# First cms chunk by plain products, first modifier chunk in seven banks with the attention half first

### Which function is being tuned?

```python
attn = softmax((x @ Wq) @ (x @ Wk).T * 512**-0.5)
attn_out = (attn @ (x @ Wv)) @ Wp + bp
cms = gelu(attn_out @ cW1 + cb1) @ cW2 + cb2 + one_hot(code)          # 512 -> 2048 -> 512
mod = gelu(concat([attn_out, cms]) @ mW1 + mb1) @ mW2 + mb2           # 1024 -> 2048 -> 512
x = clip(x + cms + mod, 0, 1)
h = gelu(x @ W_down[role] + b_down[role]) @ W_up[role] + b_up[role]   # 512 -> 256 -> 512
x = layernorm(x + h) * gamma[role] + beta[role]
```

### Which lines change?

Slot 0 computes its four output tiles (two of hidden units for each of two batches) by plain products of the blocks, 48 matmuls in banks 0 to 3; its weights are loaded unsummed, as the piece P. The sums of the attention operand are now computed in place, partly behind ScalarE's and VectorE's first work of slot 0, and slot 1 is the first to use them. B12 gets a split of its own, in ph_hi and ph_lo. Slot 8 gives each of its seven products a bank of its own: first the seven products of the attention half, then the seven of the cms half, accumulated on top, with the order of the cms operand's build changed (B22 ahead of T2). ScalarE takes one copy there instead of three, and VectorE makes seven combines instead of three. GpSimd adds the cms output to the residual in two parts, before and after the sums of weights (r, "A", 9). In `up_first` slot 8's snap copy and one of its combines take the part of the usual waits for slot 9. Cut to its core:

```diff
+BUILT = {B11: 1, B21: 2, T1: 3, B22: 4, T2: 5, T3: 6, T4: 7}
+BUILDS = 7
+CMS_T = {T1: 2, T2: 3, T3: 4, T4: 5}
+
+B12 = 7
+ATT_BUILT = {B11: 1, B21: 2, B12: 4, T1: 5, B22: 7, T2: 8, T3: 9, T4: 10}
+ATT_BUILDS = 10
+ATT_T = {T1: 1, T3: 2, T2: 3, T4: 4}
...
+BANK8 = {Q1: 0, Q5: 1, Q2: 2, Q6: 3, Q7: 4, Q4: 5, Q3: 6}
+ORDER8 = ((Q1, Q5, Q2, Q6, Q7, Q4, Q3), (Q1, Q2, Q5, Q6, Q7, Q4, Q3))
...
+                for n in range(1, SLOTS):
+                    if n == CH + 1:
+                        residual(r, 0)
                     sums((r, "A", n))
+                    if n == CH + 1:
+                        residual(r, 1)
                     if n >= CH:
                         sums((r, "C", n))
-                    if n == CH:
-                        residual(r)
 
 
         @block.tensor
...
+            def up_plain(r):
+
+                def weights(m, k):
+                    at = PLAIN_RING["P"] * BLK + (2 * k + m) * P
+                    return ring[:, 0, at:at + P], ring[:, 1, at:at + P]
+
+                pe.wait_ge(w_lo, W_AT[r, "P"])
+                pe.wait_ge(attn_lo, r * ATT_BUILDS + ATT_BUILT[B21])
+                for m in range(2):
+                    tile(bank[m][:, :], [(*weights(m, 2 * half + j), xa[:, HI_AT[blk] + j, :], xa[:, LO_AT[blk] + j, :])
+                                         for half, blk in enumerate((B11, B21)) for j in range(2)], prod_done)
+                pe.wait_ge(attn_lo, r * ATT_BUILDS + ATT_BUILT[B12])
+                for m in range(2):
+                    tile(bank[2 + m][:, :], [(*weights(m, j), ph_hi[:, 2 + j, :], ph_lo[:, 2 + j, :]) for j in range(2)], prod_done)
+                pe.wait_ge(attn_lo, r * ATT_BUILDS + ATT_BUILT[B22])
+                for m in range(2):
+                    tile(bank[2 + m][:, :], [(*weights(m, 2 + j), xa[:, HI_AT[B22] + j, :], xa[:, LO_AT[B22] + j, :])
+                                             for j in range(2)], prod_done, start=False)
+
+            def up_parted(r):
+
+                n = CH
+                pe.wait_ge(w_lo, W_AT[r, "A", n, 1])
+                pe.wait_ge(gelu_done, gelu_at(r, n - 1, 1))
+                for q in ORDER8[0]:
+                    if q == Q5:
+                        pe.wait_ge(combined, comb_at(r, n - 1, 2))
+                    if BANK8[q] >= 4:
+                        pe.wait_ge(added, added_at(r, n - 1, 1, BANK8[q] - 4))
+                    tile(bank[BANK8[q]][:, :], operand(xa, RING_A, q), prod_done)
+                pe.wait_ge(w_lo, W_AT[r, "C", n, 1])
+                for q in ORDER8[1]:
+                    pe.wait_ge(cms_lo, r * BUILDS + BUILT[OPERAND[q]])
+                    tile(bank[BANK8[q]][:, :], operand(vc, RING_C, q), prod_done, start=False)
+
             def up_first(r, n):
-                pe.wait_ge(w_lo, W_AT[r, "A" if n < CH else "C", n, 0])
-                if n:
+                pe.wait_ge(w_lo, W_AT[r, "A", n, 0])
+                if n == 1:
+                    pe.wait_ge(gelu_done, gelu_at(r, 0, 0))
+                elif n == CH + 1:
+                    pe.wait_ge(snapped, snap_at_(r, CH, 0))
+                else:
                     pe.wait_ge(gelu_done, gelu_at(r, n - 1, 1))
                 product(r, n, Q1)
-                if n:
+                if n == 1:
+                    pe.wait_ge(gelu_done, gelu_at(r, 0, 1))
+                elif n == CH + 1:
+                    pe.wait_ge(combined, comb8_at(r, C22_8))
+                else:
                     pe.wait_ge(combined, comb_at(r, n - 1, 2))
                 product(r, n, Q5)
                 pe.wait_ge(snapped, snap_at_(r, n, 0))
                 product(r, n, Q6)
+                if n == 1:
+                    pe.wait_ge(gelu_done, gelu_at(r, 0, 2))
                 product(r, n, Q2)
                 pe.wait_ge(snapped, snap_at_(r, n, 1))
                 product(r, n, Q7)
...
+                if n == CH and b == 0:
+                    pe.wait_ge(combined, comb8_at(r, C12_8))
                 for m in range(KT):
                     if n or b:
                         pe.wait_ge(added, added_at(r, n, b, m) - KT)
@@ -608,17 +693,21 @@
 
             def mlp(r):
                 for n in range(SLOTS):
+                    if n == 0:
+                        up_plain(r)
+                        continue
+                    if n == CH:
+                        up_parted(r)
+                        continue
                     up_first(r, n)
-                    first = n in (0, CH)
-                    if not first:
-                        down(r, n - 1, 0)
+                    down(r, n - 1, 0)
                     if n in LASTS:
                         down(r, n - 1, 1)
                     up_second(r, n)
                     if n in LASTS:
                         down(r, n, 0)
                         down(r, n, 1)
-                    elif not first:
+                    else:
                         down(r, n - 1, 1)
...
+            def slot0(r):
+                t0 = r * len(ATT_T)
+
+                def turn(tile):
+                    act.wait_ge(prod_done, plain_at(r, tile))
+                    act.activation(raw[:, tile, :], bank[tile][:, :], ACT.Gelu, bias=hidden_bias(r, 0, tile % 2)).then_inc(gelu_done, 1)
+
+                turn(0)
+                hidden_hi(r, 0, 0)
+                act.wait_ge(attn_t, t0 + ATT_T[T2])
+                operand_hi(xa, T2, pc[:, 1, 2:4, :], attn_hi)
+                operand_hi(xa, T3, pc[:, 1, 0:2, :], attn_hi)
+                turn(1)
+                hidden_hi(r, 0, 1)
+                act.wait_ge(attn_t, t0 + ATT_T[T4])
+                operand_hi(xa, T4, pc[:, 0, 2:4, :], attn_hi)
+                turn(2)
+                turn(3)
+
+            def slot8(r):
+                n = CH
+                act.wait_ge(prod_done, prod8_at(r, 1, Q1))
+                act.activation(snap[:, 0, :], bank[BANK8[Q1]][:, :], ACT.Copy).then_inc(snapped, 1)
+                split_hi((r, "A", n + 1, 0))
+                act.wait_ge(combined, comb8_at(r, C11_8))
+                gelu(r, n, 0, raw[:, 0, :])
+                hidden_hi(r, n, 0)
+                act.wait_ge(prod_done, prod8_at(r, 1, Q7))
+                split_hi((r, "C", n + 1, 0))
+                split_hi((r, "A", n + 1, 1))
+                act.wait_ge(combined, comb8_at(r, C22_8))
+                gelu(r, n, 3, raw[:, 3, :])
+                act.wait_ge(combined, comb8_at(r, C21_8))
+                gelu(r, n, 1, raw[:, 1, :])
+                hidden_hi(r, n, 1)
+                act.wait_ge(combined, comb8_at(r, C12_8))
+                gelu(r, n, 2, raw[:, 2, :])
+                split_hi((r, "C", n + 1, 1))
...
-                act.wait_ge(cms_t, t0 + 2)
+                act.wait_ge(cms_t, t0 + CMS_T[T1])
                 operand_hi(vc, T1, raw[:, 0:2, :], cms_hi)
-                for j in range(2):
-                    act.wait_ge(cms_t, t0 + 3 + j)
-                    operand_hi(vc, T2, raw[:, 2 + j:3 + j, :], cms_hi, j, 1)
-                act.wait_ge(cms_t, t0 + 6)
+                act.wait_ge(added, added_at(r, CH - 1, 1, 3))
+                operand_hi(vc, B22, pc[:, 1, 2:4, :], cms_hi)
+                act.wait_ge(cms_t, t0 + CMS_T[T2])
+                operand_hi(vc, T2, raw[:, 2:4, :], cms_hi)
+                act.wait_ge(cms_t, t0 + CMS_T[T3])
                 act.wait_ge(res_added, r * GROUP * KT + KT)
                 operand_hi(vc, T3, raw[:, 0:2, :], cms_hi)
-                operand_hi(vc, B22, pc[:, 1, 2:4, :], cms_hi)
+                act.wait_ge(cms_t, t0 + CMS_T[T4])
                 act.wait_ge(res_added, r * GROUP * KT + 2 * KT)
                 act.wait_ge(cms_lo, r * BUILDS + BUILT[B22])
                 operand_hi(vc, T4, raw[:, 2:4, :], cms_hi)
...
-                t_one(0, attn_f, f0 + 5, attn_t)
-                t_one(1, attn_f, f0 + 6, attn_t)
-                operand_lo(xa, T1, raw[:, 0:2, :], attn_hi, t0 + 3, attn_lo)
-                t_two(0, attn_f, f0 + 7, attn_t, step0 + 1)
-                t_two(1, attn_f, f0 + 8, attn_t, step0 + 2)
-                build_rest(xa, attn_hi, attn_lo, attn_t, t0)
+                up_lo(r, 1, 0)
+                for k in range(2):
+                    dve.wait_ge(attn_hi, t0 + 3 + k)
+                    dve.tensor_tensor(ph_lo[:, 2 + k, :], pc[:, 1, k, :], f32(ph_hi[:, 2 + k, :]), ALU.subtract).then_inc(attn_lo, 1)
+
+                dve.wait_ge(attn_lo, t0 + ATT_BUILT[B12])
+                dve.tensor_tensor(pc[:, 0, 0:2, :], pc[:, 0, 0:2, :], pc[:, 1, 0:2, :], ALU.subtract).then_inc(attn_t, 1)
+                operand_lo(xa, T1, pc[:, 0, 0:2, :], attn_hi, t0 + ATT_BUILT[T1], attn_lo)
+                operand_lo(xa, B22, pc[:, 1, 2:3, :], attn_hi, t0 + ATT_BUILT[B22] - 1, attn_lo, 0, 1)
+
+                dve.wait_ge(attn_f, f0 + 2 * KT)
+                dve.tensor_tensor(pc[:, 1, 0:2, :], pc[:, 1, 2:4, :], pc[:, 1, 0:2, :], ALU.subtract).then_inc(attn_t, 1)
```

(162 more changed lines are left out.)

8 lines of the change are left out of this document (2 added, 6 removed).

### Where does the old version spend its time?

How to read it: one execution, slowest core, us unless ns; L and a number is a source line. 1 busy time by engine, 2 the same in 40 slices (tenths; PEclk the granted TensorE clock), 3 DMA queues, 4 the chain that set the end, 5 groups by cost and what they waited for, 6 DMA issues and landing times.

```text
span 2304.0 us, 24030 instructions
## 1 busy us (share of the span) xinstructions
PE 2167.0 (94%) x9400; PEld 1772.1 (77%) x9400; DVE 1431.8 (62%) x1887; ACT 983.7 (43%) x1435; POOL 406.2 (18%) x340
## 2 busy tenths in 40 slices
PE   8989979999998997999998999799999899799997
PEld 6768857888876885888887788588887688588885
DVE  5356684555876666555677667555586766845556
ACT  5344434333445443433453544333344444333334
POOL 1001142220101123222010112322100011422200
PEclk9999999999999998999999999899999999899999
DMA  8001111111201110111212111011120211111110
GB/s 298 31 3 55 55 46 55 48 54 57 100 33 68 55 55 28 58 53 55 110 37 83 37 55 64 28 55 55 55 101 19 83 55 55 46 55 55 46 55 37
DMA packets 37121, 137.97 MB, mean 60 GB/s; under 512 B 4352, under 2 KB 4352, under 8 KB 36112
## 3 DMA queue, kind: packets, MB, share of 16 engines
q1 hardware_dynamic: 35424, 130.04, 15.9%
q10 hardware_dynamic: 1232, 6.29, 0.7%
q0 software_dynamic: 352, 0.11, 0.0%
HBM read 123.84 MB, written 12.58 MB: 59 GB/s over the span
## 4 chain that ended last, share of the span: by engine, by line
PE 84%; DVE 10%; ACT 4%; issue 1%; DMA 0%; SPq 0%; ACTq 0%; DVEq 0%
PE bank L445 28%; PE bank L446 28%; PE bank L447 28%; DVE vc L987 2%; DVE ring L945 2%; DVE pc L1061 1%; DVE lsum L1182 1%; ACT vc L710 1%; ACT ring L684 1%; DVE xs L1167 1%; DVE xa L982 1%; DVE xa L987 1%; DVE raw L1006 0%; DVE raw L1008 0%; ACT xa L710 0%
## 5 line engine op out<-in xcount | busy, mean ns | idle before, releaser
L445 PE MATMUL bank<-xa,ring 128*128 128x512 f32 x1024 | 407.3, 398 | 93.0 <-ACT snap L790 87.9
L412 POOL TENSOR_TENSOR stage_up<-stage_up 128x512 f32<-128x512 f32 x96 | 181.2, 1887 | 1661.0 <-DMA stage_up<-cms_w 1026.0
L1082 DVE TENSOR_TENSOR raw<-bank,snap 128x512 f32<-128x512 f32 x192 | 132.8, 692 | 483.2 <-PE bank L447 359.6
L445 PE MATMUL bank<-ph_hi,ring 128*128 128x512 f32 x1088 | 425.0, 391 | 0.9 <-DVE ring L945 0.9
L447 PE MATMUL bank<-ph_hi,ring 128*128 128x512 f32 x1088 | 423.3, 389 | 0.0
L446 PE MATMUL bank<-ph_lo,ring 128*128 128x512 f32 x1088 | 423.3, 389 | 0.0
L447 PE MATMUL bank<-xa,ring 128*128 128x512 f32 x1024 | 404.2, 395 | 0.0
L446 PE MATMUL bank<-xa,ring 128*128 128x512 f32 x1024 | 404.2, 395 | 0.0
L445 PEld LDWEIGHTS bank<-xa,ring 128*128 128x128 f32 x1024 | 196.0, 191 | 145.2 <-ACT snap L790 91.0
L802 ACT ACTIVATE ph_hi<-raw 128x512 fp32r<-128x512 f32 x256 | 155.6, 628 | 326.4 <-PE bank L447 324.1
L945 DVE TENSOR_TENSOR ring<-stage_up,ring 128x512 fp32r<-128x512 f32 (+2 forms) x216 | 232.0, 1102 | 50.9 <-ACT ring L684 49.9
(11 more groups left out here) (139 smaller groups left out, 2915.4 us busy)
## 6 DMA issues: line engine op xcount, KB each, us to landing
stage_up<-mod_w SPq DMA_DIRECT2D x64, 512.0 KB, 4.1
stage_up<-cms_w SPq DMA_DIRECT2D x32, 512.0 KB, 4.4
stage_down<-cms_w SPq DMA_DIRECT2D x32, 512.0 KB, 3.6
stage_down<-mod_w SPq DMA_DIRECT2D x32, 512.0 KB, 3.5
fold_staging<-fold_w SPq DMA_DIRECT2D x16, 512.0 KB, 5.2
stage_up<-folded SPq DMA_DIRECT2D x12, 512.0 KB, 3.3
stage_up<-ada_w SPq DMA_DIRECT2D x12, 512.0 KB, 4.2
folded<-pc ACTq DMA_DIRECT2D x4, 1024.0 KB, 7.8
```

What stands on the lines that cost most here:

```text
L412: pool.tensor_tensor(s3_s1, a11_a22, a21, ALU.add).then_inc(sums_ready, 1)
L445: pe.matmul(dst, lh, rh, start=start and n == 0, stop=False, skip_group_check=not start)
L1082: dve.tensor_tensor(raw[:, to, :], src[:, :], snap[:, s, :], ALU.add).then_inc(combined, 1)
```

### How fast was the old version?

| | |
|---|---|
| median of 3 runs | 2307.89 us (2307.8 to 2310.77) |
| profiled execution, its time | 2305.68 us |
| its span, mean granted clock | 2304.0 us, 0.972 |
| TensorE matmul | 2167.0 us busy (94%), 9,400 instructions |
| VectorE | 1431.8 us busy (62%) |
| ScalarE | 983.7 us busy (43%) |
| GpSimd | 406.2 us busy (18%) |
| TensorE waiting for ScalarE's snap copy (L790) | 87.9 us in 16 waits, longest 12.4 |

### Faster or slower?

The kernel now needs 4.3% less time.

The changed kernel takes 2208.41 us (median of 4 runs, 2207.33 to 2209.47) against 2307.85 us for the kernel before on the same chip: ratio 0.9567, 95% interval 0.9551 to 0.9584, 99.4 us less. The profiled span went from 2304.0 to 2205.6 us.

The account below looks back on a forecast made before the run. The prediction took TensorE to bound the kernel (2167.0 of 2304.0 us busy). Savings of 10.5 us (first cms chunk) and 13 us (first modifier chunk) over four rounds made 94 us: 2213 us, range 2192 to 2240.

Parts of the forecast that it names:

- both places: First cms chunk and first modifier chunk of a round: TensorE's idle time there, 8.19 and 12.40 us for the copy.
- 10.5 us a round: First cms chunk to the first down product: 19 us instead of 29.5.
- plain products need only the blocks: First cms chunk: 6 more matmuls (1.4 us) need only the blocks, and the sums get built beside them.
- the 1 us of waits that should remain: First cms chunk to the first down product: about 1 us of TensorE waits stays.
- the price of the 78 matmuls: First cms chunk to the first down product: 18.0 us of matmul work.
- 13 us a round: First modifier chunk and the one after: the point at 925.55 moves to about 912.5.
- The last sum of the cms output: First modifier chunk: last cms sum ready at 898.5 instead of 903.7, VectorE's operations staying stretched beside GpSimd (2.2 against 1.23 us).
- not 20: First modifier chunk: the chunk's end put at 901, the first matmul standing at 880.85.
- the hold for VectorE's combines and the next chunk's weight split: Behind the first modifier chunk: five combines of 0.7 us and the split hold TensorE about 4 us.
- The attention half put first: First modifier chunk: seven banks let all 42 attention matmuls (9.7 us) run first, to about 890.5.
- The price of slow matmuls: Both chunks: matmuls come slowly behind the copy waits; in the modifier chunk some were expected to come slowly again.
- the rival outcome: Both chunks: VectorE's queue makes waits as long as the old; 2313 us; slower by over 0.2% given 0.03.

### Why was the prediction right, and which of its terms were off?

The prediction was 2213 us and the kernel took 2208.4 us: it forecast 94 us less, and 99.4 us were measured. The bottleneck and both places were right. Single terms were off, and in the second place two errors hid each other.

**The main cause.** TensorE lost its time in the first cms chunk and the first modifier chunk of a round because products that shared bank 0 waited for ScalarE's copy of it (snap), and this copy stood in ScalarE's queue behind the build of the whole operand. TensorE waited 87.9 us for such copies before and waits 1.2 us now. ScalarE's timeline in the kernel before, first cms chunk of round 1:

```profile
709.89 1.06 ACT L710 ACTIVATE xa<-raw 128x1024 fp32r<-128x1024 f32 x1 [3.15 <-DVE raw L1008]
710.86 1.04 ACT L710 ACTIVATE xa<-pc 128x1024 fp32r<-128x1024 f32 x1
713.38 1.06 ACT L710 ACTIVATE xa<-raw 128x1024 fp32r<-128x1024 f32 x1 [1.48 <-DVE xa L987]
714.34 0.58 ACT L790 ACTIVATE snap<-bank 128x512 f32<-128x512 f32 x1
```

ScalarE itself stood idle for 3.15 and 1.48 us of that time, waiting for VectorE while the copy stood behind. That the place in the queue is the larger part of the cause was shown by moving the three copies up in the kernel before and changing nothing else on ScalarE, TensorE or in the banks (VectorE got one wait, for an order that it had before): 2243.9 us, 64.5 us less than the kernel before, where the whole change gives 99.4. (The Trainium skill, PSUM — Partial Sum Buffer, section Engine vs sequencer instructions, says that ScalarE's and VectorE's queues are strictly first in, first out; this trace agrees, with a copy whose product was done at 705.4 us in round 1 and that ran at 714.3 us, behind the build's last part.) The other third, some 35 us, lies mostly in the first cms chunk, whose products need no built sum any more: the stretch up to the first down product took 29.5 us a round, 24.3 us with the early copies, 17.7 us with the plain products. With the early copies 4.4 us of waits for VectorE's sums, 1.4 us for a gelu and 0.8 us for the next chunk's copy were left in that stretch (round 1); with the plain products all of them are gone. What the four banks and the gelus that read them directly add to that was not tested apart.

**First cms chunk: 10.5 us a round were forecast, 11.8 measured.** The step was right that plain products need only the blocks: 78 matmuls in 17.69 us, 0.227 us each, back to back. The terms that were off are the 1 us of waits that should remain, which is zero, and the price of the 78 matmuls, put at 18.0 us and measured at 17.7. With the operand's build finished ahead of the first gelu the waits would have been there: one of 1.33 us for a copy appeared, and the kernel took 2212.8 us.

**First modifier chunk: 13 us a round were forecast, 12.4 measured,** but not by the steps given. GpSimd's work beside VectorE's build of the cms operand, round 1 of the changed kernel (L461 is the residual, L446 a sum of weights):

```profile
849.04 8.01 POOL L461 TENSOR_TENSOR xs<-xs,pc 128x512 f32<-128x512 f32 x4
857.01 2.24 POOL L446 TENSOR_TENSOR stage_up<-stage_up 128x512 f32<-128x512 f32 x1
```

The stretch behind it, rounds 1 and 2 of the changed kernel (stretch, its length, busy us with instruction counts of TensorE, weight loads, VectorE, ScalarE, GpSimd, then granted clock, DMA share and GB/s):

```profile
860.39:876.25 15.86, 13.04 (x49) 9.58 (x49) 15.06 (x18) 10.43 (x16) 2.13 (x2) 0.89 0.10 33
1392.13:1407.99 15.86, 14.41 (x48) 10.52 (x48) 15.06 (x18) 10.42 (x16) 2.14 (x2) 0.78 0.10 33
```

- The last sum of the cms output was put 17.7 us after the chunk's start; it came after 20.8 us. VectorE's 1024-wide operations were indeed stretched, four of them to 2.3 us, because GpSimd's second half of the residual (8.0 us) and its weight sums ran all along beside them. With the residual cut to 8 columns they returned to 1.23 us once GpSimd was idle, the sum came after 16.0 us, and the kernel took 2193.8 us. GpSimd's residual beside the build thus costs 14.6 us of the changed kernel; its weight sums still ran beside a part of the build there and stretched single operations to 2.33 us. (The Trainium skill, SBUF — State Buffer, section Who interferes with whom, says that a VectorE instruction with two inputs in SBUF contends with a GpSimd instruction that reads SBUF; the runs agree, 2.3 us against 1.23 us.)
- The chunk therefore ended 23.9 us after its start, not 20. In return the hold for VectorE's combines and the next chunk's weight split was 2.11 us, not 4, and in round 1 no slow matmul followed it. Errors of about +4 and -3 us nearly canceled, which was luck.
- What bounds the changed kernel there is VectorE. The stretch from the end of TensorE's 2.6 us wait for the sum T2 to the third product of the next chunk took 15.86 us in all four rounds, with VectorE busy 15.05 to 15.06 us of it, however fast TensorE's matmuls ran (granted clock 0.78 to 0.91).
- The attention half put first was called the reason for the gain there. It is worth little by itself: with both halves of each product in turn, but seven banks, the kernel took 2215.6 us, 7.1 us more than the changed kernel, since an attention half in the middle fills the wait for the next sum almost as well. With only the three copies moved up in the kernel before, the stretch up to the first down product had already gone from 52.9 to 42.3 us a round; seven banks, the new order of the halves and the new order of the build made it 40.5; of these only the order of the halves was tested alone.

**The clock.** The price of slow matmuls was in the forecast only as part of measured stretches. In the kernel before, the same view shows half clock behind the long waits:

```profile
714.97:720.25 5.28, 5.28 (x13) 4.13 (x13) 0.72 (x1) 1.88 (x2) 0.00 (x0) 0.50 0.00 0
887.67:890.40 2.73, 2.73 (x6) 1.84 (x6) 2.66 (x4) 0.63 (x1) 2.10 (x2) 0.50 0.00 0
...
903.01:908.16 5.15, 5.15 (x13) 4.03 (x14) 0.72 (x1) 0.00 (x0) 0.00 (x0) 0.52 0.00 0
```

A granted clock of 0.50 is 1.2 of 2.4 GHz. The 24 matmuls behind the two waits for a copy (12 each) took 10.4 us and take 5.4 us at full clock, 5 us a round. The six in the middle line stand ahead of the wait of 12.40 us for the copy, so that by these rows they cost nothing: had they been faster, that wait would have begun earlier. After the change six matmuls of that chunk are slow in rounds 0 and 1 and 12 or 13 in rounds 2 and 3, behind the 2.6 us wait for a sum, and they cost nothing either: with the clock at 0.89 in round 1 and at 0.78 in round 2 the stretch above took the same 15.86 us. So at most 5 us a round, 20 of the 99 us, are clock given back with the waits for the copies; this is an estimate from these rows.

**What stayed without influence:** the rival outcome, that VectorE's queue turns the old waits into new ones of the same length. It does make new ones, 5.4 us a round in the first modifier chunk against 15.8 us before, but never as long, as TensorE works on between them. The 24 added matmuls (5.5 us) are in the measured stretches. The two parts do not touch each other: with the change to the modifier chunk alone the kernel took 2255.2 us, and 2208.4 us plus the 46.8 us of the first cms chunks is 2255.2.

### What carries over to other kernels?

When a trace puts a long wait down to a short copy out of an accumulator bank, look at what stands ahead of the copy in its engine's queue before restructuring: here its place in the order was two thirds of the gain. A copy moved up must be followed through every later link (the third copy waited on a gelu, the gelu on a combine behind the build; with only two copies moved the gain was 37 us and not 64.5). Most of the rest came with work that needs nothing of what is being built, even at 8 products instead of 7. What is still to be had (up to 14.6 us here, measured with most of the residual left out) lies in keeping GpSimd's additions away from the stretch where VectorE sets the pace.

### What did the runs show of the hardware beyond what I expected?

A wait of 2.6 us of TensorE does not fix what the clock does behind it. In the changed kernel six matmuls were slow behind this wait in round 1 (860.39 us; granted clock 0.50 up to 863.12) and some 13 in round 2 (1392.13 us). With the attention operand's build finished ahead of the first gelu, the same wait for the same sum stood at 861.70 us in round 1, no matmul behind it was slow, and the granted clock was 1.00 up to 868.00. The waits of 7.6 us and more were followed by slow matmuls every time, in both kernels that had them in the first cms chunk (the one before, and the one with the change to the modifier chunk alone).

```profile
861.70 0.50 PE L481 MATMUL bank<-vc,ring 128*128 128x512 f32 x1 [2.58 <-DVE vc L1112]
```
